# The lower-bound step of a top-k search moves from VectorE to GpSimd

**Profiler page.** How to read it: one execution, slowest core, us unless ns; L and a number is a source line. 1 busy time by engine, 2 the same in 40 slices (tenths; PEclk the granted TensorE clock), 3 DMA queues, 4 the chain that set the end, 5 groups by cost and what they waited for, 6 DMA issues and landing times.

```text
span 704.3 us, 29192 instructions
## 1 busy us (share of the span) xinstructions
PE 529.8 (75%) x11912; PEld 452.1 (64%) x11912; DVE 537.3 (76%) x2138; ACT 302.5 (43%) x1316; POOL 101.1 (14%) x247
## 2 busy tenths in 40 slices
PE   2001666524979898998979799989789997999872
PEld 1001444304779877986978698779669986987751
DVE  5999999987695888778677867877586778676642
ACT  3179666462443434443524343343334343433422
POOL 2220000031020014003100400130031005000102
PEclk9555555556555555555555555555555555555555
DMA  9123000000000000000000000000000000000000
GB/s 315 74 60 119 3 1 2 1 0 1 3 2 4 3 4 3 3 11 3 4 13 4 4 3 11 4 3 4 14 3 3 9 6 3 4 10 3 3 10 7
DMA packets 8360, 13.00 MB, mean 18 GB/s; under 512 B 764, under 2 KB 6936, under 8 KB 8216
## 3 DMA queue, kind: packets, MB, share of 16 engines
q1 hardware_dynamic: 8072, 10.50, 4.4%
q10 hardware_dynamic: 144, 0.52, 0.3%
HBM read 9.98 MB, written 1.05 MB: 16 GB/s over the span
## 4 chain that ended last, share of the span: by engine, by line
PE 56%; DVE 28%; ACT 9%; issue 5%; POOL 1%; DMA 1%; SPq 0%; DVEq 0%; ACTq 0%; POOLq 0%
PE pk L865 30%; PE pk L843 7%; DVE hit L1023 5%; PE pk L781 4%; PE psA L747 4%; DVE hpart L1302 3%; PE psA L808 2%; PE psA L781 2%; PE psB L765 2%; DVE hpart L1297 2%; ACT w_d L506 2%; ACT wq L506 2%; DVE sg L1037 2%; DVE bigS L1299 2%; DVE yc L1178 1%
## 5 line engine op out<-in xcount | busy, mean ns | idle before, releaser
L865 PE MATMUL pk<-hpart,whi 128*128 128x4 f16 (+1 forms) x5120 | 229.9, 168 | 20.2 <-DVE hpart L1302 20.1
L865 PEld LDWEIGHTS pk<-hpart,whi 128*128 128x128 f16 x5120 | 196.2, 104 | 22.5 <-DVE hpart L1302 22.5
L865 PE MATMUL pk<-hpart,wlo 128*128 128x4 f16 x3072 | 184.9, 168 | 20.1 <-DVE hpart L1297 11.6
L865 PEld LDWEIGHTS pk<-hpart,wlo 128*128 128x128 f16 x3072 | 141.2, 105 | 32.3 <-DVE hpart L1297 15.1
L843 PEld LDWEIGHTS pk<-w_g,idS 128*128 128x128 bf16 x1536 | 106.7, 115 | 51.5 <-issue 29.3
L624 ACT ACTIVATE rrow<-pk 128x8 f32<-128x8 f32 x256 | 46.7, 182 | 198.8 <-PE pk L865 197.8
L1292 DVE TENSOR_TENSOR_SCAN npre<-rrow,pk 128x24 f32<-128x24 f32 x256 | 53.8, 210 | 91.6 <-ACT rrow L624 90.2
L843 PE MATMUL pk<-w_g,idS 128*128 128x8 bf16 (+1 forms) x1536 | 108.0, 180 | 12.6 <-DVE wmean L1319 8.7
L1297 DVE TENSOR_TENSOR_SCAN hpart<-zrow,nrow 128x32 f16<-128x32 f32 x256 | 66.5, 260 | 29.9 <-ACT nrow L628 27.8
L843 PE MATMUL pk<-w_u,idS 128*128 128x8 bf16 (+1 forms) x768 | 89.2, 172 | 0.0
L673 PE MATMUL psA<-onesb,hit 128*128 128x1 bf16 x512 | 33.7, 170 | 58.2 <-DVE hit L1023 54.7
(11 more groups left out here) (226 smaller groups left out, 897.6 us busy)
## 6 DMA issues: line engine op xcount, KB each, us to landing
w_g<-in_L_ffn_w_gate_dram SPq DMA_DIRECT2D x2, 1024.0 KB, 6.1
w_u<-in_L_ffn_w_up_dram SPq DMA_DIRECT2D x2, 1024.0 KB, 7.3
w_d<-in_L_ffn_w_down_dram SPq DMA_DIRECT2D x2, 1024.0 KB, 7.9
xs<-in_x_dram SPq DMA_DIRECT2D x4, 256.0 KB, 6.0
out_dram<-res SPq DMA_DIRECT2D x32, 32.0 KB, 1.5
whh<-in_L_cond_W_hh_dram SPq DMA_DIRECT2D x1, 768.0 KB, 9.8
wih<-in_L_cond_W_ih_dram SPq DMA_DIRECT2D x1, 768.0 KB, 10.9
cond_bc<-in_cond_dram ACTq DMA_DIRECT2D x1, 512.0 KB, 5.0
```

The lines of the kernel that those rows point to most:

```text
L865: mm = nc.tensor.matmul(o, lhsT, rhs, start=False, stop=(last is not None and k == KC - 1), skip_group_check=True)
```

**Starting point.**

| what | before |
|---|---|
| time, median of 3 runs | 705.06 us (704.71 to 707.01) |
| the profiled execution's own time / its span | 706.31 us / 704.3 us |
| busy: TensorE, VectorE, ScalarE, GpSimd | 529.8, 537.3, 302.5, 101.1 us |
| first search stretch, 63.5 to 95.9 us | VectorE busy 30.37 of 32.40 us, GpSimd 0.00 |
| second search stretch, 101.0 to 132.8 us | VectorE busy 30.68 of 31.80 us, GpSimd 0.00 |
| compare, line 1023 | 128 instructions, median 407 ns |
| lower bound, line 1030 | 64 instructions, median 211 ns |
| decision, line 1037 | 64 instructions, median 219 ns |

**Computes.**

```python
def cond0(emb_s, emb_t, att, k):             # x is att; k = 2560
    adj = emb_s * emb_t * softmax(att, -1) / sqrt(n)
    adj = adj.at[:, diag, diag].set(-inf)
    flat = adj.reshape(g, n * n)
    _, idx = top_k(flat, k)
    return zeros.at[rows, idx].set(1.0).reshape(g, n, n)

x = x + ffn0(cond0(fside, cond[:, None, :], x, 2560))   # quantized SwiGLU block
x = x + ffn1(gru(cond, x))                              # 256 GRU steps, quantized block
```

**Change tried.**

`low` becomes two buffers for each search, read by pass parity. GpSimd computes the new bound with two dependent additions (`low + sg`, then the constant `nhalf`) and signals each; the old VectorE instruction and its wait are gone. A decision now waits until GpSimd's second addition for that pass and group is done.

```diff
--- before.py
+++ after.py
@@ -98,7 +98,8 @@
         klamp = khi
         hit = sb("hit", [P, B, ROW], BF16)
         cnt_sb = sb("cnt_sb", [P, B], F16)
-        low = [sb(f"low{s}", [P, B], F32) for s in range(2)]
+        low = [[sb(f"low{s}{i}", [P, B], F32) for i in range(2)] for s in range(2)]
+        lowt = sb("lowt", [P, B], F32)
         sg = [sb(f"sg{s}", [P, B], F32) for s in range(2)]
         thr = [sb(f"thr{s}", [P, B], F32) for s in range(2)]
         gt = sb("gt", [P, B, ROW], BF16)
@@ -380,6 +381,16 @@
             nc.gpsimd.memset(selT[:, :, NBLK, :], 0.0).then_inc(zpad_ok, 1)
             pool.wait_ge(gmax2_ok, 1)
             nc.gpsimd.partition_all_reduce(gred[:, :], gmax[:, :], P, ABSMAX).then_inc(gred_ok, 1)
+            pool.wait_ge(low_init, 2)
+            for s in range(2):
+                for p in range(16):
+                    for g in range(2):
+                        two, n = slice(2 * g, 2 * g + 2), 32 * s + 2 * p + g + 1
+                        pool.wait_ge(sg_ok, n)
+                        nc.gpsimd.tensor_tensor(lowt[:, two], low[s][p % 2][:, two], sg[s][:, two], ALU.add).then_inc(low_ok, 1)
+                        pool.wait_ge(low_ok, 2 * n - 1)
+                        nc.gpsimd.tensor_tensor(low[s][1 - p % 2][:, two], lowt[:, two], nhalf[:, p:p + 1].broadcast_to([P, 2]),
+                                                ALU.add).then_inc(low_ok, 1)
             def n_bias(par):
 
                 pool.wait_ge(bhn_ok, 3)
@@ -948,7 +959,7 @@
                 dve.wait_ge(x_in[b], 16)
                 v.tensor_reduce(nrmax[:, b, :], xs[:, b, :, :], AX.X, ALU.max, negate=True).then_inc(nrmax_ok, 1)
             for s in range(2):
-                v.memset(low[s][:, :], 0.0).then_inc(low_init, 1)
+                v.memset(low[s][0][:, :], 0.0).then_inc(low_init, 1)
                 v.memset(sg[s][:, :], 0.0).then_inc(sg_ok, 1)
 
             dve.wait_ge(cond_in, 16)
@@ -1020,41 +1031,30 @@
 
                     if b % 2 == 0:
                         dve.wait_ge(sg_ok, p * 2 + (32 * s + 1 + b // 2))
-                    v.tensor_scalar(hit[:, b, :], keys[:, b, :], low[s][:, b:b + 1], sg[s][:, b:b + 1],
+                    v.tensor_scalar(hit[:, b, :], keys[:, b, :], low[s][p % 2][:, b:b + 1], sg[s][:, b:b + 1],
                                     ALU.subtract, ALU.is_ge).then_inc(hit_ok, 1)
-
-                def lower(p, g):
-
-                    two = slice(2 * g, 2 * g + 2)
-                    dve.wait_ge(hit_ok, p * 4 + (64 * s + 2 * g + 2))
-                    v.scalar_tensor_tensor(low[s][:, two], low[s][:, two], nhalf[:, p:p + 1], sg[s][:, two],
-                                           ALU.add, ALU.add).then_inc(low_ok, 1)
 
                 def decide(p, g):
                     two = slice(2 * g, 2 * g + 2)
-                    wait(dve, low_ok, p * 2 + (32 * s + g + 1))
+                    dve.wait_ge(low_ok, 2 * (p * 2 + (32 * s + g + 1)))
                     dve.wait_ge(total_ps, p * 2 + (32 * s + g + 1))
                     v.tensor_scalar(sg[s][:, two], psB_bank[g][:, 0:2], float(TOPK), stepv[:, p:p + 1],
                                     ALU.is_ge, ALU.mult).then_inc(sg_ok, 1)
 
                 for b in range(B):
                     compare(0, b)
-                lower(0, 0)
                 decide(0, 0)
                 for p in range(1, 16):
-                    lower(p - 1, 1)
                     compare(p, 0)
                     compare(p, 1)
                     decide(p - 1, 1)
-                    lower(p, 0)
                     compare(p, 2)
                     compare(p, 3)
                     decide(p, 0)
-                lower(15, 1)
                 decide(15, 1)
 
                 dve.wait_ge(sg_ok, 32 * s + 34)
-                v.scalar_tensor_tensor(thr[s][:, :], low[s][:, :], -0.5, sg[s][:, :], ALU.add, ALU.add).then_inc(thr_ok, 1)
+                v.scalar_tensor_tensor(thr[s][:, :], low[s][0][:, :], -0.5, sg[s][:, :], ALU.add, ALU.add).then_inc(thr_ok, 1)
 
             dve.wait_ge(low_init, 2)
             dve.wait_ge(khi_ok, B)
```

**Predicted.** The prediction took the searches as bound by VectorE and the loop around it. With next to nothing back from the update and GpSimd's length hidden, 7.7 us of interference on about 705 us gave 712.5 us, range 704.3 to 727.

**Outcome.** Run time stayed within half a per cent, up by 0.24%.

The changed kernel takes 707.02 us (median of 20 runs, 705.71 to 708.36) beside 705.26 us of the kernel before (20 runs). The ratio is 1.0024, with a 95% interval of 1.0017 to 1.0031: slower by 1.76 us.

What follows compares the result with a forecast made beforehand.

Steps and rivals of the forecast that it cites:

- Nothing back from the removed update: Searches: removing 64 VectorE updates of 0.21 us returns next to nothing, as each stands in a gap the compares wait out.
- GpSimd's own length is hidden: Searches: a pair of GpSimd additions ends about 0.55 us after its decision; the bound is needed only about 1.9 us later.
- Interference, 64 x 0.12 = 7.7 us: Searches: GpSimd additions hold up compares or decisions by 0.12 us per half pass, 7.7 us in all; 24 us at full price.
- Nothing later gives it back: After the searches: selection and the recurrence follow them, so the 7.7 us lost there is not recovered.

**Why the prediction was right about the side and wrong about the cause.**

**Main cause.** The change shortened VectorE's program by 64 instructions. VectorE pauses at certain places of that program, and the shift put eight such pauses into the recurrent steps, 70 to 520 us after the code that was changed: seven of 0.23 to 0.31 us for which the profile shows no reason, and one that delayed a step by about 0.33 us. The lags at the twelve steps where the start of a step jumped sum to about 1.8 us in the two traces; the measured loss is 1.76 us (707.02 against 705.26 us). With 64 idle memsets put back at the head of VectorE's program, and the change otherwise whole, the ratio to the kernel before was 1.0004 (0.9995 to 1.0013). With 64 such memsets in the *unchanged* kernel it was 1.0022 (1.0012 to 1.0032).

**Nothing back from the removed update: right.** The prediction held that the 0.21 us update stood in a gap which the compares wait out anyway. With the update gone, a compare pair still starts 0.26 us after the decision starts. The searches together took 68.84 us instead of 69.02, so at most about 0.2 us came back.

**GpSimd's own length is hidden: right.** The two additions, 194 ns each and 0.27 us apart, end about 0.55 us after the end of the decision that starts them, and the bound is needed a pass of 1.9 us later. Where the trace shows a decision waiting for another engine, that engine is TensorE and never GpSimd.

**Interference, 64 x 0.12 = 7.7 us: wrong, and the step that failed.** The prediction let GpSimd's additions hold up the compares or decisions by 0.12 us in each of 64 half passes. It was priced from weight preparation, where a 128x64 int32 instruction of VectorE waited 1.4 us behind a long GpSimd multiplication, and carried over to the compares as "the same kind of instruction". Both are TENSOR_SCALAR, but the compare reads int16 and writes bf16, and next to it the additions cost nothing: 409 ns a compare against 407, additions at 194 ns although 120 of the 128 run wholly under compares, half passes of about 0.93 us on both sides. The term measured zero within what the traces resolve. It is why 712.5 us was forecast: an added 7.4 us, and 1.76 us came, from elsewhere. Why a long multiplication holds VectorE up and these short additions do not was not tested.

**"Nothing later gives it back": the blind spot.** The prediction took the selection and the recurrence for unchanged because no line of them was. Their instructions were the same, but their places in VectorE's program were not, and there lay all of the loss. That the time came out on the slower side was luck, not the reason given.

**What the pause is.** The traces show only its place and length. The Trainium skill, "Runtime: NRT & Kernel Launch", section "Instruction fetch mechanics", says that each engine's instruction memory is refilled in blocks of 256 instructions and that crossing a block boundary is mostly hidden. A pause at fixed places of the program would agree with such refills, but here the pattern came back with a shift of 128 instructions, and the pauses cost 0.23 to 0.31 us each. That they are refills is not shown by a run. Nor does every such place pause: of those of the kernel before the trace shows one, 0.26 us in the second search (113.66 us), while others pass without a gap as long as 0.1 us although VectorE works there (in the first search at 85.5 us, in the recurrence at 322.8 us). What decides this stays open.

**What to carry to other kernels.**

A change of the number of instructions in one engine's program moves everything behind it, and in a long latency-bound loop that alone can be worth a quarter of a per cent either way: here 64 idle instructions added made the unchanged kernel slower by 0.22% and took the changed one back to its start. When a small loss or gain sits in code that was not touched, follow one repeated instruction through both traces, look for jumps of the lag and for idle time that the profile charges to no other engine, and shift the program with idle instructions at its head before the change itself is blamed. At equal shift, moving this small update to GpSimd was worth nothing, because it had been hidden already.

**What the runs showed of the hardware that was not expected.**

**The pauses are regular.** Counted in the listing of VectorE's built program, the first pause seen came after 64 instructions. Those of the changed kernel's recurrence stand before instructions 576, 1091 and 1217, the eighth before 1473: at or just behind 64 plus a multiple of 128 (576, 1088, 1216, 1472). The pauses in the second search, of the kernel before and of the changed one, both stand before instruction 320, which is 64 plus 256, at different points of the search. With 128 idle memsets at the head of the program the pauses of the recurrence stayed before the same operations, and with 64 they were gone. Not every place of this kind shows a pause.

**In weight preparation an addition waited for a whole VectorE instruction.** In the changed kernel the four additions that need no decision run early, while VectorE prepares weights. The timeline there:

```profile
51.05 2.29 DVE L1024 TENSOR_TENSOR w_u<-w_u 128x2048 f32<-128x2048 f32 x1
51.94 1.47 POOL L390 TENSOR_TENSOR lowt<-low,sg 128x2 f32<-128x2 f32 x1 [6.67 <-issue]
53.38 2.29 DVE L1026 TENSOR_TENSOR w_u<-w_u 128x2048 f32<-128x2048 f32 x1
53.48 2.25 POOL L392 TENSOR_TENSOR low<-lowt,nhalf 128x2 f32<-128x2 f32 x1
55.59 1.22 DVE L1017 TENSOR_SCALAR w_d<-w_d 128x2048 f32<-128x2048 f32 x1
55.68 1.18 POOL L390 TENSOR_TENSOR lowt<-low,sg 128x2 f32<-128x2 f32 x1
56.84 1.23 DVE L1019 TENSOR_SCALAR w_d<-w_d 128x2048 int32<-128x2048 int32 x1
56.94 1.18 POOL L392 TENSOR_TENSOR low<-lowt,nhalf 128x2 f32<-128x2 f32 x1
```

The same 128x2 addition that takes 0.19 us under a compare took 1.18 to 2.25 us here and ended just after VectorE's instruction each time (53.41 and 53.34 us, 55.73 and 55.67, 56.86 and 56.81, 58.12 and 58.07). VectorE's lengths were those of the kernel before (2.29, 1.22 and 1.23 us). In these cases, and where VectorE waited 1.4 us behind a long GpSimd multiplication, the one that began later waited; under the compares neither did. The Trainium skill, "GPSIMD Engine Reference", section "Specifications", lists GpSimd's interfaces to SBUF (the on-chip memory that holds these tiles) as shared with VectorE, with contention for VectorE instructions that have two inputs from that memory or run in a two-port mode. The two-input instructions of 51.05 and 53.38 us agree with it; in which mode the one-input ones of 55.59 and 56.84 us ran, no run shows.

**TensorE's clock did not matter to the searches.** The granted clock there was 1.00 (2.4 GHz) in the profile of the changed kernel and 0.50 (1.2 GHz) before, and a half pass took about 0.93 us at either. The changed kernel with 64 memsets at its head ran its searches at 0.50 as well, and they took 68.79 us from the first compare to the last threshold, beside 68.84 us at 1.00. Executions of one and the same kernel had mean clocks from 0.516 to 0.622, so the change does not account for it.
